# A spectral layer's mode mixing: another queue for its weights, another engine for one block copy, its products in a loop

### What is the reference?

```python
v = _gn(x)                                        # group norm, 32 groups of 2 channels
res = einsum('nhwi,io->nhwo', v, res_w) + res_b
x_ft = rfft2(transpose(v, (0, 3, 1, 2)), norm='ortho')
blk0 = x_ft[:, :, :32, :32]                       # 64 x 32 modes are kept
blk1 = x_ft[:, :, 224:, :32]
out0 = einsum('nixy,xyio->noxy', blk0, W0)        # W0, W1 complex, one 64x64 matrix a mode
out1 = einsum('nixy,xyio->noxy', blk1, W1)
y = transpose(irfft2(out_ft, norm='ortho'), (0, 2, 3, 1))
out = x + silu(y + res)
```

### What was edited?

- The weight DMAs of the mixing are issued by GpSimd instead of SyncE. The same bytes go to the same slots, behind the same waits; the loads of slots 6 and 7 for the first round now stand behind GpSimd's loads of the scales.
- The copy of partitions 96 to 127 into the blocks moves from GpSimd to VectorE, behind VectorE's own copy.
- TensorE's 64 cells, written out one by one before, are a hardware loop of 8 rounds with 8 cells in its body.
- The first image's modes come as 48 early and 16 late rows instead of 56 and 8, and the early part waits for 6 rounds of stores instead of 7.
- ScalarE runs silu once on one column after it has issued the late loads.

```diff
--- before.py
+++ after.py
@@ -192,7 +192,6 @@
         z_ready = sem("z_ready")
         dve_blocks = sem("dve_blocks")
         act_blocks = sem("act_blocks")
-        pool_blocks = sem("pool_blocks")
         mix_done = sem("mix_done")
         mix_banks = sem("mix_banks")
         mixed_stored = [sem(f"mixed_stored{m}") for m in range(4)]
@@ -258,27 +257,6 @@
                 refill(N - 1, two)
 
 
-            def load_weights(s, it):
-                rows = w0_rows if s < 4 else w1_rows
-                for part in range(2):
-                    sp.dma_start(ring[:, s, part * CELL // 2:(part + 1) * CELL // 2].rearrange(
-                                     "p (a q f) -> p a q f", a=1, f=4 * C),
-                                 rows[:, ds(4 * it + s % 4, 1), part * GK // 2:(part + 1) * GK // 2, :]
-                                 ).then_inc(w_loaded[s], 16)
-
-            for s in range(0, XSLOTS, 2):
-                sp.wait_ge(stats_done, CHUNKS * N - XSLOTS + s + 2)
-                sp.wait_ge(fw_done, CHUNKS * N - XSLOTS + s + 2)
-                if s == XSLOTS - 2:
-                    sp.wait_ge(fh_done, 4 * N)
-                load_weights(s, 0)
-                load_weights(s + 1, 0)
-            with sp.Fori(0, 7) as it:
-                for s in range(XSLOTS):
-                    sp.wait_ge(mix_done, 4 + 8 * it + s + 1)
-                    load_weights(s, it + 1)
-
-
             def load_unit(s, unit):
 
                 sp.dma_start(x_unit[s], x_units[:, ds(BAND * unit, BAND), :]).then_inc(x2_loaded[s], 16)
@@ -289,10 +267,10 @@
                 sp.dma_start(out_units[:, ds(BAND * unit, BAND), :], x_unit[s]).then_inc(stored[s], 16)
 
             for m in range(4):
-                sp.wait_ge(mixed_stored[m], 16 * 8)
+                sp.wait_ge(mixed_stored[m], 16 * 7)
             for ri in range(2):
-                sp.dma_start(first_modes[ri * KH:ri * KH + KH - 8].rearrange("p (g t) o -> p g (t o)", t=4),
-                             mixed_out[0, ri, 0:KH - 8]).then_inc(early_loaded, 16)
+                sp.dma_start(first_modes[ri * KH:ri * KH + KH - 16].rearrange("p (g t) o -> p g (t o)", t=4),
+                             mixed_out[0, ri, 0:KH - 16]).then_inc(early_loaded, 16)
             for s in range(USLOTS):
                 sp.wait_ge(mix_done, 4 + KH - 8 + s + 1)
                 if s == 2:
@@ -333,6 +311,19 @@
         def _(pool):
             pool.memset(ones[:, :], 1.0).then_inc(ones_set, 1)
 
+            def load_weights(s, it):
+                rows = w0_rows if s < 4 else w1_rows
+                for part in range(2):
+                    pool.dma_start(ring[:, s, part * CELL // 2:(part + 1) * CELL // 2].rearrange(
+                                       "p (a q f) -> p a q f", a=1, f=4 * C),
+                                   rows[:, 4 * it + s % 4:4 * it + s % 4 + 1, part * GK // 2:(part + 1) * GK // 2, :]
+                                   ).then_inc(w_loaded[s], 16)
+
+            for s in range(0, XSLOTS - 2, 2):
+                pool.wait_ge(stats_done, CHUNKS * N - XSLOTS + s + 2)
+                pool.wait_ge(fw_done, CHUNKS * N - XSLOTS + s + 2)
+                load_weights(s, 0)
+                load_weights(s + 1, 0)
             pool.wait_ge(turned, FILLS // 2 * N)
             nc.gpsimd.memset(blocks[:, 2:4].rearrange("p b q v f n r -> p (b q v f n r)"), 0.0).then_inc(blocks_cleared, 1)
             pool.wait_ge(chan_ready, N)
@@ -343,11 +334,13 @@
                 pool.dma_start(scale_quad[32 * r:32 * (r + 1), :, :], scale_dram.rearrange("(a c) n -> c a n", a=2)
                                ).then_inc(scales_loaded, 16)
 
-            pool.wait_ge(blocks_cleared, 3)
-            for i in range(KH):
-                pool.wait_ge(z_ready, i + 1)
-                pool.wait_ge(mix_done, i + 1)
-                nc.gpsimd.tensor_copy(blocks[96:128, i % 4, :, :, 3], zed[96:128, i % 2]).then_inc(pool_blocks, 1)
+            pool.wait_ge(stats_done, CHUNKS * N)
+            pool.wait_ge(fh_done, 4 * N)
+            for s in range(XSLOTS - 2, XSLOTS):
+                load_weights(s, 0)
+            for i in range(XSLOTS, KH):
+                pool.wait_ge(mix_done, 4 + i - XSLOTS + 1)
+                load_weights(i % XSLOTS, i // XSLOTS)
 
             pool.wait_ge(scales_loaded, 16 * BAND)
             pool.wait_ge(res_loaded, 96)
@@ -376,7 +369,6 @@
                     nc.gpsimd.tensor_scalar(w_cur[:, n % 2, a, :], w_quad[:, a, :], scale_quad[:, a, n:n + 1], None,
                                             ALU.mult).then_inc(weights_ready, 1)
 
-            pool.wait_ge(pool_blocks, KH)
             scale_weights(0)
             pool.wait_ge(weights_ready, 2)
             pool.wait_ge(correction_ready, 1)
@@ -465,8 +457,9 @@
             for m in range(4):
                 act.wait_ge(mixed_stored[m], 16 * 9)
             for ri in range(2):
-                act.dma_start(first_modes[(ri + 1) * KH - 8:(ri + 1) * KH].rearrange("p (g t) o -> p g (t o)", t=4),
-                              mixed_out[0, ri, KH - 8:KH]).then_inc(late_loaded, 16)
+                act.dma_start(first_modes[(ri + 1) * KH - 16:(ri + 1) * KH].rearrange("p (g t) o -> p g (t o)", t=4),
+                              mixed_out[0, ri, KH - 16:KH]).then_inc(late_loaded, 16)
+            nc.scalar.activation(spare[:, 9:10], const[:, 0:1], ACT.Silu)
 
 
             def silu(n, u, cur):
@@ -631,16 +624,15 @@
                     find_correction()
                 if i >= 2:
                     dve.wait_ge(act_blocks, i - 1)
-                    dve.wait_ge(pool_blocks, i - 1)
                     dve.wait_ge(dve_blocks, i - 1)
                 k, sign = (4 * it + s, 1) if s < 4 else (MODE - 4 * it - (s - 4), -1)
                 combine(k, sign, zed[:, i % 2]).then_inc(z_ready, 1)
                 dve.wait_ge(z_ready, i + 1)
                 dve.wait_ge(mix_done, i + 1)
-                nc.vector.tensor_scalar(blocks[0:32, i % 4, :, :, 0], zed[0:32, i % 2], 1.0, None, ALU.mult
+                nc.vector.tensor_scalar(blocks[0:32, i % 4, :, :, 0], zed[0:32, i % 2], 1.0, None, ALU.mult)
+                nc.vector.tensor_scalar(blocks[96:128, i % 4, :, :, 3], zed[96:128, i % 2], 1.0, None, ALU.mult
                                         ).then_inc(dve_blocks, 1)
             dve.wait_ge(act_blocks, KH)
-            dve.wait_ge(pool_blocks, KH)
             dve.wait_ge(dve_blocks, KH)
 
 
@@ -769,12 +761,10 @@
                 ins.then_inc(shifts_summed, 1)
 
 
-            for it in range(8):
+            with pe.Fori(0, 8) as it:
                 for s in range(8):
-                    i = 8 * it + s
-                    pe.wait_ge(dve_blocks, i + 1)
-                    pe.wait_ge(act_blocks, i + 1)
-                    pe.wait_ge(pool_blocks, i + 1)
+                    pe.wait_ge(dve_blocks, 8 * it + s + 1)
+                    pe.wait_ge(act_blocks, 8 * it + s + 1)
                     pe.wait_ge(w_loaded[s], 32 * (it + 1))
                     if s % 2 == 0:
                         pe.wait_ge(mix_banks, 4 * it + s // 2 + 1)
```

### What did one profiled run look like?

How to read it: one execution, slowest core, us unless ns; L and a number is a source line. 1 busy time by engine, 2 the same in 40 slices (tenths; PEclk the granted TensorE clock), 3 DMA queues, 4 the chain that set the end, 5 groups by cost and what they waited for, 6 DMA issues and landing times.

```text
span 1419.2 us, 56831 instructions
## 1 busy us (share of the span) xinstructions
PE 1264.8 (89%) x25666; PEld 846.7 (60%) x25666; DVE 1105.5 (78%) x2148; ACT 590.4 (42%) x844; POOL 114.4 (8%) x121
## 2 busy tenths in 40 slices
PE   5799889888977676766999999999999999999997
PEld 1344444444456576666666666666666666666664
DVE  6899999999866545442887888878878878888896
ACT  1334442443355444433444444434444444444432
POOL 0000000000013222214001001000010010000000
PEclk9999999999999989998999999999999999999999
DMA  9999999999969999987599999999999999999997
GB/s 326 348 349 349 346 348 348 347 348 345 348 213 341 363 361 364 365 257 213 197 406 373 400 373 371 379 343 396 360 362 374 359 369 373 361 359 362 363 404 278
DMA packets 350709, 491.04 MB, mean 346 GB/s; under 512 B 11622, under 2 KB 217478, under 8 KB 350470
## 3 DMA queue, kind: packets, MB, share of 16 engines
q1 hardware_dynamic: 339414, 471.54, 96.3%
q0 software_dynamic: 2208, 7.35, 2.3%
q10 hardware_dynamic: 8848, 8.52, 1.8%
HBM read 344.76 MB, written 142.61 MB: 343 GB/s over the span
## 4 chain that ended last, share of the span: by engine, by line
PE 63%; issue 6%; DVE 0%; ACT 0%; POOL 0%; DVEq 0%; ACTq 0%; POOLq 0%
PE psum L813 18%; PE psum L825 16%; PE psum L836 10%; PE psum L786 10%; PE psum L800 9%; DVE ring L658 0%; ACT work L479 0%; POOL work L350 0%; ACT L479 0%; ACT work L460 0%; DVEq L107 0%; ACT spectrum L486 0%; ACT work L449 0%; DVE spectrum L597 0%; ACT work L459 0%
## 5 line engine op out<-in xcount | busy, mean ns | idle before, releaser
L658 DVE TENSOR_TENSOR ring<-psum,ring 128x512 f32<-128x512 f32 x512 | 328.3, 686 | 145.8 <-PE psum L836 140.7
L479 ACT ACTIVATE work<-psum 128x1024 f32<-128x1024 f32 x256 | 248.4, 1023 | 385.2 <-PE psum L825 385.1
L525 DVE BATCH_NORM_STATS2 cells<-ring 128x6 f32<-128x256 f32 x1024 | 338.8, 416 | 23.2 <-DMA ring<-x 22.9
L652 DVE STREAM_TRANSPOSE work<-ring 128x2048 f32<-128x2048 f32 x128 | 299.8, 2342 | 25.9 <-DMA ring<-x 25.9
L709 PE MATMUL psum<-ring,const 64*64 64x512 f32 x2048 | 241.9, 610 | 34.3 <-DMA ring<-x 21.8
L813 PE MATMUL psum<-work,w_cur 32*64 32x512 f32 x4096 | 261.3, 600 | 2.2 <-issue 0.8
L825 PE MATMUL psum<-const,spectrum 64*128 64x256 f32 x2048 | 250.3, 384 | 0.8 <-ACT spectrum L486 0.8
L836 PEld LDWEIGHTS psum<-const,work 64*128 64x128 f32 x4096 | 156.8, 139 | 106.0 <-issue 93.3
L825 PEld LDWEIGHTS psum<-const,spectrum 64*128 64x128 f32 x2048 | 186.4, 188 | 33.1 <-issue 14.0
L786 PE MATMUL psum<-ring,work 128*64 128x64 f32 x4096 | 142.3, 234 | 66.1 <-issue 64.4
L786 PEld LDWEIGHTS psum<-ring,work 128*64 128x64 f32 x4096 | 137.9, 149 | 70.6 <-issue 69.3
(11 more groups left out here) (64 smaller groups left out, 529.8 us busy)
## 6 DMA issues: line engine op xcount, KB each, us to landing
ring<-x SPq DMA_DIRECT2D x256, 512.0 KB, 8.6
ring<-x SPq DMA_DIRECT2D x128, 1024.0 KB, 9.8
out<-ring SPq DMA_DIRECT2D x127, 1024.0 KB, 7.4
ring<-w SPq DMA_DIRECT2D x128, 512.0 KB, 7.8
mixed_modes<-work ACTq DMA_DIRECT2D x32, 256.0 KB
work<-mixed_modes POOLq DMA_DIRECT2D x14, 512.0 KB, 9.9
out<-ring SPq DMA_DIRECT2D x4, 256.0 KB, 3.8
work<-mixed_modes SPq DMA_DIRECT2D x2, 448.0 KB
```

Source lines behind the costliest of these rows:

```text
L479: nc.scalar.activation(tail_cell[u % 2][:, :, i:i + 3:2, :].rearrange("p m r q -> p r m q"), psum[:, 2 * i:2 * i + 2, :].rearrange("p r (m ...
L525: ins = nc.vector.bn_stats(cells[:, n % 2, two, g:g + 2, :].rearrange("p e k -> p (e k)"), rows[:, :, 2 * g:2 * g + 4].rearrange("p h (e c ...
L652: nc.vector.transpose(xt[u % 2], x_flat[u % USLOTS]).then_inc(xt_ready, 1)
L658: ins = nc.vector.tensor_tensor(row, psum[:, bank, :], row, ALU.add)
```

### How fast was the old version?

| | |
|---|---|
| time, median of 3 runs (lowest to highest) | 1419.31 us (1416.96 to 1422.68) |
| profiled execution: its own time, its span | 1420.97 us, 1419.2 us |
| busy over the span: PE, PEld, DVE, ACT, POOL | 1264.8, 846.7, 1105.5, 590.4, 114.4 us |
| products of the mixing (L786), first to last start | 427.6 to 635.3 us |
| their idle time before them, by "issue" | 133.7 us in 61 gaps |
| 512 KB weight DMA, from issue to landing | 7.8 us (median of 128) |
| instruction fetch in 440 to 620 us (queue q8) | 28 packets, 0.46 MB |

### Faster or slower?

The kernel now needs 0.59% more time.

| | before | changed |
|---|---|---|
| median (lowest to highest) | 1419.78 us (1416.96 to 1422.68), 6 runs | 1427.54 us (1422.14 to 1430.24), 6 runs |
| ratio, 95% interval | | 1.0059 (1.0043 to 1.0075) |
| profiled execution: own time, span | 1420.97, 1419.2 us | 1422.14, 1420.3 us |

The change makes the kernel slower by 0.6%. The profiled execution of the changed kernel is the shortest of its six, so its span shows less of the loss than the medians do; what follows compares stages.

What follows compares the result with a forecast made beforehand. The mixing was taken as bound by full DMA engines at 359 GB/s, with TensorE close behind, held by instruction fetches. 1419.3 less 10 (loop) and 1.3 (table load) gave 1408 us, range 1393 to 1434 us.

Steps and rivals of the forecast that it cites:

- second way to a loss: Mixing: GpSimd's queue moves the weights more slowly than 359 GB/s; no own size or chance, slower by over 0.5% had 0.30.
- GpSimd's issues: Mixing: weight issues on GpSimd take about 0.7 us each, 1.4 us a cell of 3.25 us, so they fit.
- the gaps by "issue": Mixing: TensorE's 2.6 to 2.9 us idle about every 256 instructions, read as waiting for the next block of the unrolled program.
- The strongest way to a loss: Loop body not kept: 7 jumps back each expose a fetch, 27 us, about 1445 us; slower by over 0.5% had 0.30.
- the 10 us that were counted on: Mixing: gain expected from the loop, about half of the 23 us between ending at 635 and 612 us.
- The term that was too large: Mixing's end: pure transfer of 56 MB weights and 8 MB stores, 180 us from 428 us, ending at 612, not 635 us.
- weights wait for TensorE: Mixing: last weight load issued at 611 us lands 7.8 us later, last cell begins at 633 us, so TensorE is late.
- The table load of 1.28 us: ScalarE before the first silu: the early silu takes this load off the path, a gain of 1.3 us in the sum.
- VectorE's second copy: Mixing: costs VectorE 0.42 us a cell, within its slack, as it is busy 90 us in 180.
- The 48 early and 16 late rows: First image's modes: the new split changes nothing that the prediction could count.
- TensorE's wait before the inverse transform: After the mixing, before the inverse transform: this wait of 9.62 us was expected to stay.

### Why was the prediction wrong?

Forecast were 1408 us and a gain; measured were 1427.54 us against 1419.78 us, a loss of 0.6%.

**The main cause of the loss: the first six weight loads overtook the last of x.** Before, one queue carried both, so the weights stood behind x. In the changed kernel they have a queue of their own, whose only waits are for free slots, and these are fulfilled while 2.7 MB of x are still on the way (SyncE's queue moved so much from GpSimd's first issue at 385.7 us until x was in at 412 us). The DMA engines were already full (343 to 350 GB/s in either kernel), so this adds nothing; it only changes the order. From 390 to 400 us the new queue moved 2.55 MB in 695 packets and x 0.92 MB in 925; before, SyncE's one queue moved 3.41 MB, with x issued first. TensorE waited 15.2 us for x, its last 32 matmuls took 5.10 us instead of 3.66 us at a granted clock that had fallen to 0.50 in the pause, and the mixing started 18.0 us later. Six loads are 6.3 MB, and at 349 GB/s 18 us, which bounds what they can displace. With these six loads alone put back on SyncE's queue the kernel took 1409.78 us (0.9956 of before); with them left on GpSimd's queue but held until x had landed, 1411.05 us (0.9953). Against the changed kernel's ratio of 1.0059 both give back 1.0%, some 15 us: more than the whole loss.

The Trainium skill, page "DMA: Bandwidth & Descriptors", section "Queues, rings and completion order", states that each DMA engine takes the queues that have work in turn, one packet at a time. The trace agrees only roughly, and it doesn't show that its packets are those of the page: the two queues moved 695 and 925 packets from 390 to 400 us, and 836 and 436 from 400 to 410 us. As one queue's packets hold 3.7 KB (2.55 MB / 695) and the other's 1.0 KB, x got 26% of the bytes in the first of these stretches. No run here changed the packet size alone, so how much of the 15 us hangs on it stays open.

**The step that failed.** The prediction looked at the mixing only. It took the move to another queue for a question of rate (its second way to a loss was that GpSimd's queue moves the weights more slowly), and of the first stage it counted nothing. But the diff moves the issue of weights that starts at 388.0 us before and at 385.7 us in the changed kernel, 40 us and more before the first product, while x is still in flight. The waits in the code were the same; the order that the shared queue had given was nowhere written, and it went.

**A slower queue wasn't the cause.** From 480 to 600 us GpSimd's queue and the stores together moved 378 GB/s in the changed kernel, and 371 and 372 GB/s in the two kernels that keep the queue and bring x in on time; with the loop and all weights on SyncE's queue it was 363 GB/s. GpSimd's issues took 0.77 us each, as forecast from 0.7 us, and stayed out of the way. The faster rate is worth nothing that can be measured: 1409.78 and 1411.05 us with GpSimd's queue, 1411.64 us with all weights on SyncE's.

**The loop: the mechanism was right, the size was off.** The prediction read the gaps by "issue" as waits for instruction blocks that a loop removes if TensorE keeps its body. It does: from 440 to 620 us the instruction queue moved 5 packets instead of 28, and the idle time by "issue" before the mixing's matmuls fell from 64.4 us to 4.9 us (the 133.7 us in 61 gaps given for the kernel before add TensorE's weight loads, which run beside them). The strongest way to a loss that the prediction named, a whole fetch exposed at each of the 7 jumps back, 27 us, didn't come. With the products written out again the kernel took 1429.8 us (ratio 1.0098) and its mixing 202.6 us instead of 196.8 us, so the loop is worth about 5.5 us (the ends of the two intervals, 1.0075 and 1.0081, 1.0043 and 1.0116, allow 1 to 10 us), and not the 10 us that were counted on. Even written out, the mixing is 5 us shorter than the 207.9 us of before; which of the other parts, or the later start behind weights that were already in, gives these 5 us wasn't tried.

The term that was too large is the end of the mixing, put at 612 us instead of 635 us as for a pure transfer of 64 MB, 180 us (178 us by its own numbers). With the loop and the weights on SyncE it came at 627.7 us. From the first product (427.4 us) to the landing of the last weights (624.2 us) the DMA engines moved 69.4 MB there, not 64: the 56 loads behind the first 8 and the stores are 67.1 MB if a MB is a million bytes, as in the view's GB/s, and the rest is what was left of the first 8 loads, x and the first modes. At 359 GB/s that is 193 us, and the mean rate was 353 GB/s, as it stood at 275 GB/s from 428 to 440 us and at 338 GB/s from 600 to 620 us. That weights wait for TensorE, as the prediction had it, held only at the end. In the middle the DMA engines were full without the loop and with it (share 1.09, 363 and 364 GB/s, both on SyncE's queue), and the gap of the instruction fetch only hid the wait for weights.

The Trainium skill, page "Runtime: NRT & Kernel Launch", section "Instruction fetch mechanics", states that instructions come in blocks of 16 KiB (256 instructions) and gives TensorE room for 2,048. By these figures a body of about 1,024 stays in, and the trace agrees: 1 packet on the instruction queue from 480 to 600 us. The same section also states a window of two pages, outside of which a taken branch has to fetch; by that the jump back over four blocks would fetch each time, and here the measurement decides against it.

**The small terms.** The table load of 1.28 us left the path: it now runs at 646.62 us while ScalarE waits; what this is worth wasn't timed alone. VectorE's second copy was counted at 0.42 us a cell. It took 0.42 us where SyncE issued the weights (mean of 64), and 0.61 us in the changed kernel, where GpSimd did. It ends some waits of TensorE, 6.9 us of them in 7 gaps, but with all of the change except the queue the kernel took 1411.64 us and is still 0.5% faster than before, so it doesn't turn the sign. The 48 early and 16 late rows weren't tried alone. TensorE's wait before the inverse transform, counted as staying at 9.62 us, was 6.94 us. The last stage, from the first silu to the end, took 744.7 us in the changed kernel and 749.8 us before; its code is the same in all kernels here and it took 744.8 to 749.6 us in the four experiments, so this difference isn't read as an effect.

### What carries over to other kernels?

A queue that two streams share is also an ordering: before moving one of them to another queue, look at the moment when both are in flight, and ask which of them the next engine needs first. If the DMA engines are full there, a prefetch that comes too early delays what is needed now; gate it on the landing of that, or leave it behind it in the same queue. A loop whose body TensorE can hold removes instruction fetches, but it pays only where the fetch and not the data ends the wait.

### What did the runs show of the hardware?

- TensorE repeated a body of about 1,024 instructions almost without fetching: 1 packet of the instruction queue in 120 us, where written-out products needed 19. Written out, its matmuls of 64 columns stood idle without a releaser for 59.2 us in 31 gaps; in the loop for 4.9 us in 2.
- The weights moved in packets of 3.6 to 3.7 KB from GpSimd's queue and 1.0 KB from SyncE's, with the same access pattern; with the loop, the traffic of the mixing ran at 371 to 378 GB/s with the first and at 363 GB/s with the second.
- The same copy on VectorE (32 partitions of 512 elements) took 0.61 us on average where GpSimd issued the weights and 0.42 us where SyncE did; why wasn't tried.
- A pause of 15.2 us brought the granted clock to 0.50, and the next 32 matmuls took 5.10 us instead of 3.66 us.
